# The first two steps of an attention and feed-forward kernel in another order on all engines

**Profile.** How to read it: one execution, slowest core, us unless ns; L and a number is a source line. 1 busy time by engine, 2 the same in 40 slices (tenths; PEclk the granted TensorE clock), 3 DMA queues, 4 the chain that set the end, 5 groups by cost and what they waited for, 6 DMA issues and landing times.

```text
span 309.8 us, 10744 instructions
## 1 busy us (share of the span) xinstructions
PE 282.5 (91%) x4098; PEld 211.0 (68%) x4122; DVE 265.9 (86%) x709; ACT 255.7 (83%) x336; POOL 201.2 (65%) x388
## 2 busy tenths in 40 slices
PE   7889689888899989999999989999999998889885
PEld 2778377676567857787678856787778776755453
DVE  2896869997799879996999889996999599969985
ACT  3955987869789997999899988998899879866582
POOL 7066779797676669756876677666956573571641
PEclk9999799999999999999999999999999999999999
DMA  7893240035001420052004300132003100110012
GB/s 240 251 310 130 71 138 0 2 80 162 2 2 44 149 85 0 17 169 85 0 17 125 100 29 0 45 108 87 0 19 104 54 2 17 53 37 2 0 37 68
DMA packets 19711, 22.00 MB, mean 71 GB/s; under 512 B 2144, under 2 KB 17632, under 8 KB 19424
## 3 DMA queue, kind: packets, MB, share of 16 engines
q1 hardware_dynamic: 18704, 21.06, 22.0%
q10 hardware_dynamic: 976, 0.53, 0.6%
HBM read 17.39 MB, written 4.19 MB: 70 GB/s over the span
## 4 chain that ended last, share of the span: by engine, by line
PE 66%; DVE 19%; issue 7%; ACT 7%; DVEq 0%; ACTq 0%
PE bank L668 18%; PE gv_ps L826 10%; PE ffn_ps L859 7%; PE bank L758 6%; PE bank L784 6%; DVE wraw L1508 6%; PE gv_ps L730 6%; DVE hmax L1519 4%; PE ffn_ps L848 4%; DVE stat L1367 2%; PE bank L658 2%; PE ffn_ps L865 2%; ACT h8T L1170 2%; PE bank L865 1%; PE ffn_ps L800 1%
## 5 line engine op out<-in xcount | busy, mean ns | idle before, releaser
L826 PE MATMUL gv_ps<-w_gv,z8T 128*128 128x512 bf16 x236 | 61.5, 380 | 7.5 <-issue 2.7
L1156 ACT ACTIVATE sg<-gv_ps,cg 128x1024 f32<-128x1024 f32 x32 | 35.7, 1116 | 13.0 <-PE gv_ps L826 13.0
L1165 ACT ACTIVATE h<-wraw,hq 128x1024 int16<-128x1024 f32 x31 | 35.6, 1148 | 11.4 <-DVE hq L1531 11.1
L1508 DVE SCALAR_TENSOR_TENSOR wraw<-gv_ps,cg,sg 128x1024 f32<-128x1024 f32 x32 | 40.8, 1276 | 2.7 <-ACT sg L1156 2.0
L826 PEld LDWEIGHTS gv_ps<-w_gv,z8T 128*128 128x128 bf16 x256 | 22.4, 98 | 27.0 <-issue 3.6
L1519 DVE TENSOR_REDUCE hmax<-wraw 128x1 f32<-128x1024 f32 x32 | 38.7, 1210 | 0.5
L1140 ACT ACTIVATE probs<-gv_ps 128x1024 f32<-128x1024 f32 x32 | 31.8, 1026 | 2.9 <-PE gv_ps L730 2.7
L859 PE MATMUL ffn_ps<-w_out,h8T 128*128 128x256 bf16 x232 | 30.2, 273 | 3.3 <-ACT h8T L1170 3.3
L1170 ACT ACTIVATE h8T<-ffn_ps 128x1024 bf16<-128x1024 int16 x29 | 29.6, 1019 | 2.1 <-PE ffn_ps L848 1.9
L784 PE MATMUL bank<-w_o,avT 128*128 128x256 f32 x128 | 30.3, 380 | 0.4 <-ACT avT L1183 0.4
L758 PEld LDWEIGHTS bank<-v_bd,probs 128*32 128x32 f32 (+1 forms) x1504 | 25.4, 118 | 7.3 <-DVE probs L1406 2.7
(11 more groups left out here) (183 smaller groups left out, 729.8 us busy)
## 6 DMA issues: line engine op xcount, KB each, us to landing
y_out<-wraw SPq DMA_DIRECT2D x30, 128.0 KB, 1.7
ctx_t<-ctxT SPq DMA_DIRECT2D x14, 256.0 KB, 3.3
x_t<-x SPq DMA_DIRECT2D x7, 512.0 KB, 3.9
xb<-x SPq DMA_DIRECT2D x7, 512.0 KB, 4.5
wraw<-wgvT SPq DMA_DIRECT2D x2, 1024.0 KB, 7.8
wraw<-woutT SPq DMA_DIRECT2D x1, 1024.0 KB, 12.1
x_t<-x SPq DMA_DIRECT2D x2, 256.0 KB, 2.8
xb<-x SPq DMA_DIRECT2D x2, 256.0 KB, 7.0
```

Of the source, the lines that this page charges most:

```text
L826: mm = nc.tensor.matmul(gv_ps[:, part, half, :], z8T[:, i, t * P:(t + 1) * P], w_gv8[:, i, at:at + GROUP], start=i == 0, stop=i == KC - 1)
L1156: nc.scalar.activation(sg[:, t % 2, :], gv_ps[:, 1, :, :].rearrange("p a n -> p (a n)"), ACT.Silu, scale=cg[:, t:t + 1]).then_inc(silu_rea ...
L1165: nc.scalar.activation(h8[:, t % 2, :], h_t[:, t % 2, :], ACT.Copy, scale=hq[:, t % 2:t % 2 + 1]).then_inc(h8_ready, 1)
L1508: nc.vector.scalar_tensor_tensor(out=h_t[:, b, :], in0=gv_ps[:, 0, :, :].rearrange("p a n -> p (a n)"), scalar=cg[:, t:t + 1], in1=sg[:, b ...
```

**Old kernel.**

| | us |
|---|---|
| time, median of 3 (311.23 to 314.15) | 312.5 |
| profiled execution: its own time | 311.58 |
| profiled execution: span | 309.8 |
| TensorE matmul busy | 282.5 (91%) |
| TensorE weight load busy | 211.0 (68%) |
| VectorE busy | 265.9 (86%) |
| ScalarE busy | 255.7 (83%) |
| GpSimd busy | 201.2 (65%) |

**Reference program.**

```python
def reference(x, ctx, mask, ...):
    h = layernorm(x)
    q, k, v = h @ Wq.T + bq, ctx @ Wk.T + bk, ctx @ Wv.T + bv   # 16 heads of 16
    s = clip(q k^T / 4, -50, 50); s = where(mask, s, -50)
    a = softmax(s) @ v
    d = rs * (a @ Wo.T + bo)
    x = x + layernorm(d) * ln_gamma + ln_beta
    # feed-forward, with rounded activations and weights
    z = act_quant(rmsnorm(layernorm(x)) * norm_w)      # round to +-127 of the row's maximum
    gv = z @ weight_quant(w_gv).T                      # w / mean|w| rounded to -1, 0, 1
    value, gate = split(gv)                            # 1024 each
    h = act_quant(value * silu(gate))
    return x + h @ weight_quant(w_out).T
```

**Patch.** Group 0's x gets a buffer of its own, so the load of group 1's x is issued without waiting for the norm of group 0, and that norm is applied by VectorE. The second half of |w_gv| is summed by ScalarE and rounded by VectorE in two passes; w_out is rounded by ScalarE and bounded by VectorE, both in the second step, where its sum is taken too. In the second step keys and values of group 2 come before its queries, and its norm, transposes and context split change place. Banks change with the order, and fewer filler matmuls (`busy`) stand at the start and in the first step. The matmuls of `weigh` are 32 columns wide in step 6 as in the loop. The diff, cut to its core:

```diff
+        x_first = sb("x_first", [P, LEAD, D])
...
-            return (ffn_ps, bank[1])[i]
+            return ffn_ps
+
+        def x_tile(k, t):
+            return x_first[:, t - LEAD, :] if first_group(k) else x_t[:, t, :]
...
-                sp.dma_start(x_t[:, span(k), :], x_rows(k)).then_inc(x_loaded, 16)
+                sp.dma_start(x_first[:, :, :] if first_group(k) else x_t[:, span(k), :], x_rows(k)).then_inc(first_x_loaded if first_group(k) else x_loaded, 16)
...
             load_ctx(0)
+            load_x(1)
             sp.dma_start(w_v[:, :, :], wvT.rearrange("(c p) n -> p c n", p=P)).then_inc(loaded_w[2], 16)
             load_ctx(1)
             sp.dma_start(mask_i[:, :], maskT).then_inc(loaded_mask, 16)
-            sp.wait_ge(xh_ready, nth(0, TILES, last(0)))
-            load_x(1)
...
             load_x(2)
+            sp.wait_ge(ctx_split, nth(1, KC, 1))
+            load_ctx(2)
...
-            ahead_norm(0)
-            x_norm(0)
+            n = span(0)
+            pool.wait_ge(mv1_done, nth(0, TILES, last(0)))
+            tt(ve1[:, n], mv1[:, n, 1], c_eps[:, n], ALU.add).then_inc(ve1_done, 1)
+            pool.wait_ge(ve1_done, nth(0, 1, 0))
+            tt(rstd1[:, n], ve1[:, n], c_root[:, 0, n], ALU.pow).then_inc(rstd1_done, 2)
+            pool.sem_inc(norm1_ready, 1)
+            ahead_norm(1)
+            x_norm(1)
             pool.wait_ge(bounds_ready, 1)
             tops(0)
-            ahead_norm(1)
-            x_norm(1)
...
                 feed_norm(0, 1)
-                ahead_norm(2)
-                x_norm(2)
...
                 feed_scales(0, 1)
                 clip_last(1)
+                split_ctx(2)
+                ahead_norm(2)
+                x_norm(2)
                 out_base(0, 2)
                 out_base(0, 3)
                 residual(1)
+                out_norm(1, 0)
                 split_x(2)
+                out_norm(1, 1)
                 ahead_norm(3)
-                split_ctx(2)
-                out_norm(1, 0)
-                out_norm(1, 1)
                 x_norm(3)
                 feed_norm(1, 0)
                 tops(2)
...
-                    pe.wait_ge(wsum_ready, len(parts))
+                    pe.wait_ge(wsum_ready, 1)
+                    pe.wait_ge(wsum_second_ready, 1)
...
                         pe.wait_ge(exp_done, nth(0, TILES, last(0)))
-                        pe.wait_ge(v_copied, nth(1, HALVES, 0))
...
@@ -749,7 +761,7 @@
                     elif t == 3:
                         pe.wait_ge(av_ready, nth(k, TILES, 0))
                 where = where[:, 0:2 * HPC * VS].rearrange("p (e h j) -> p e h j", e=2, h=HPC)
-                wide = SEQ if isinstance(k, int) else SEQ // 2
+                wide = SEQ if isinstance(k, int) and k != LAST - 2 else SEQ // 2
                 for h in range(HPC):
                     for c in range(KC):
                         for first in range(0, SEQ, wide):
@@ -929,7 +941,7 @@
                 nxt(weigh, 0)
 
             pe.wait_ge(idle_set, 1)
-            busy(12, ffn_ps)
+            busy(8, ffn_ps)
             pe.wait_ge(loaded_eye, 16)
             for c in range(KC):
                 x_turn(0, c, gv_bank[c])
@@ -945,67 +957,74 @@
 
             scores(0, 2)
             scores(0, 3)
-            pe.wait_ge(k_copied, nth(0, KC, 1))
-            k_project(1, 0, bank[1])
+            x_turn(1, 0, bank[0])
+            x_turn(1, 1, bank[1])
             weigh(0, 2, bank[2])
             pe.wait_ge(exp_done, nth(0, TILES, last(0)))
             weigh(0, 3, gv_bank[0])
-            x_turn(1, 0, bank[0])
-            pe.wait_ge(k_copied, nth(1, KC, 0))
-            x_turn(1, 1, bank[1])
 
             def first_step():
+                pe.wait_ge(xT_copied, nth(1, KC, 0))
+                k_project(1, 0, bank[0])
                 av_turn(0, 1, gv_bank[3])
                 output_bias()
-                pe.wait_ge(xT_copied, nth(1, KC, 0))
-                k_project(1, 1, bank[0])
                 o_project(0, 1, bank[2])
                 weight_sums((0, 1))
-                v_project(1, 0, gv_bank[1])
-                q_project(1, 0, bank[1])
-                pe.wait_ge(k_copied, nth(1, KC, 1))
+                pe.wait_ge(xT_copied, nth(1, KC, 1))
+                k_project(1, 1, bank[1])
+                q_project(1, 0, gv_bank[2])
+                pe.wait_ge(k_copied, nth(1, KC, 0))
                 q_project(1, 1, bank[0])
+                pe.wait_ge(means_ready, 1)
+                v_project(1, 0, ffn_ps)
                 pe.wait_ge(d_ready, nth(0, TILES, TILES - 1))
                 v_project(1, 1, bank[2])
                 scores(1, 0)
                 scores(1, 1)
-                busy(8, bank[1])
+                busy(2, bank[1])
+                pe.wait_ge(v_copied, nth(1, HALVES, 0))
+                z_turn(0)
                 scores(1, 2)
                 scores(1, 3)
-                busy(2, bank[1])
-                z_turn(0)
-                weight_sums((2,))
                 weigh(1, 0)
 
             def second_step():
                 weigh(1, 1, bank[0])
-                pe.wait_ge(means_ready, 2)
-                pe.wait_ge(z8T_copied, nth(0, 1, 0))
-                x_turn(2, 0, ffn_ps)
+                gate(0, 2)
                 weigh(1, 2, bank[1])
                 weigh(1, 3)
-                gate(0, 2)
+                value(0, 2)
                 av_turn(1, 0)
-                pe.wait_ge(xT_copied, nth(2, KC, 0))
-                x_turn(2, 1, ffn_ps)
-                value(0, 2)
+                gate(0, 3)
                 av_turn(1, 1)
-                gate(0, 3)
+                pe.wait_ge(z8T_copied, nth(0, 1, 0))
+                weight_sums((2,))
                 o_project(1, 0)
                 value(0, 3)
+                pe.wait_ge(means_ready, 2)
+                k_project(2, 0, ffn_ps)
+                pe.wait_ge(d_ready, nth(1, TILES, 1))
+                x_turn(2, 0, bank[2])
                 o_project(1, 1)
-                q_project(2, 0)
+                pe.wait_ge(k_copied, nth(2, KC, 0))
+                x_turn(2, 1, ffn_ps)
+                pe.wait_ge(avT_copied, nth(1, HALVES, 1))
+                k_project(2, 1, bank[1])
+                pe.wait_ge(xT_copied, nth(2, KC, 0))
+                v_project(2, 0, bank[2])
                 h_turn(0, 2)
-                q_project(2, 1)
+                pe.wait_ge(d_ready, nth(1, TILES, TILES - 1))
+                v_project(2, 1, bank[0])
+                pe.wait_ge(k_copied, nth(2, KC, 1))
+                q_project(2, 0, bank[1])
+                pe.wait_ge(v_copied, nth(2, HALVES, 0))
+                q_project(2, 1, bank[2])
                 down(0, 2)
-                k_project(2, 0)
-                k_project(2, 1)
-                v_project(2, 0)
                 h_turn(0, 3)
-                down(0, 3)
                 scores(2, 0)
                 scores(2, 1)
-                v_project(2, 1)
+                down(0, 3)
+                pe.wait_ge(v_copied, nth(2, HALVES, 1))
                 x_turn(3, 0)
                 scores(2, 2)
...
+            def gv_magnitudes():
+                act.wait_ge(loaded_wffn[1], 16)
+                act.wait_ge(pool_set, 10)
+                nc.scalar.activation(w_gv8[:, 1, :], wraw[:, 1, :], ACT.Abs, accum_out=wsum[:, 1:2]).then_inc(wsum_second_ready, 1)
...
+            def weight_round():
 
                 act.wait_ge(winv_ready, 1)
-                nc.scalar.activation(wraw[:, part, :].bitcast(I32), wraw[:, part, :], ACT.Copy, scale=winv[:, 0:1]).then_inc(wround_ready, 1)
+                nc.scalar.activation(wraw[:, 0, :].bitcast(I32), wraw[:, 0, :], ACT.Copy, scale=winv[:, 0:1]).then_inc(wround_ready, 1)
+
+            def out_round():
+
+                act.wait_ge(winv_out_ready, 1)
+                nc.scalar.activation(wraw2[:, :, :].bitcast(I32), wraw2[:, :, :], ACT.Copy, scale=winv[:, 1:2]).then_inc(out_round_ready, 1)
...
+            q_evac(0, 0, gv_bank[KC])
             w_highs(2)
-            ctx_highs(1, (0,))
-            q_evac(0, 0, gv_bank[KC])
-            ctx_highs(1, (1,))
             q_evac(0, 1, gv_bank[KC + 1])
             k_evac(0, 0)
             k_evac(0, 1)
             v_evac(0, 1, bank[2])
             exps(0, 2)
...
-            k_evac(1, 0, bank[1])
+            ctx_highs(1)
             x_evac(1, 0, bank[0])
             x_evac(1, 1, bank[1])
...
             def first_step():
+                x_highs(1)
+                gv_magnitudes()
+                k_evac(1, 0, bank[0])
                 av_evac(0, 1, gv_bank[3])
-                x_highs(1)
-                k_evac(1, 1, bank[0])
-                v_evac(1, 0, gv_bank[1])
-                weight_round(0)
-                q_evac(1, 0, bank[1])
+                k_evac(1, 1, bank[1])
+                weight_round()
+                q_evac(1, 0, gv_bank[2])
                 q_evac(1, 1, bank[0])
-                v_evac(1, 1, bank[2])
+                v_evac(1, 0, ffn_ps)
```

(118 more changed lines are left out.)

**Effect.** The kernel now needs 1.3% more time.

The changed kernel takes 315.78 us, median of 6 runs (314.67 to 316.35). The kernel before, run beside it, takes 311.53 us (309.39 to 314.15). The ratio is 1.013, 95% interval 1.0103 to 1.0157: slower by about 4.2 us. The profiled execution took 316.35 us with a span of 314.5 us.

What follows compares the result with a forecast made beforehand. From about 15 to 76 us VectorE was taken as nearest to full, with the first feed-forward matmuls waiting for it. Of 3.3 + 1 + 3.2 = 7.5 us about 3.3 us were kept: 309.2 us, range 305.5 to 312.8.

Steps and rivals of the forecast that it cites:

- The gate 3.3 us earlier: First step, VectorE before gate(0,2): idle 2.53 us and 2.8 us of work leave, 2.0 us come: 3.3 us earlier.
- The scores of group 1, for which I gave 1 us: TensorE, 2.02 us wait behind the queries: ScalarE's 1.24 us eviction of values comes later, so some 1 us won.
- I keep a little under half of 3.3 + 1 + 3.2 = 7.5 us, so about 3.3 us: Sum of gate, group 1 scores and VectorE's second-step gains, cut because they overlap and ScalarE takes some work.
- Later steps only shift: Steps after the two rewritten ones: claimed to move in time only, with no gain or loss of their own.
- The 3.2 us less work of VectorE in front of the first hidden product: Second step: passes of 1.24, 1.56 and 1.64 us become one of about 1.24 us, mostly before that product.
- The way to lose that I had named: GpSimd's 5 us more in the second step delays the third group's scores beyond the gain: about 316 us; slower 0.12.

**Why the prediction was wrong.**

I had forecast 309.2 us (305.5 to 312.8), faster; measured were 315.78 us against 311.53 us, slower by 4.2 us.

**The gate 3.3 us earlier: right.** The first feed-forward gate (half of z times w_gv, on TensorE), which had waited for the rounding of w_gv, started at 42.55 instead of 46.57 us, 4.0 us earlier. The scores of group 1, for which I gave 1 us, came 1.5 us earlier.

**The step that failed: "I keep a little under half of 3.3 + 1 + 3.2 = 7.5 us, so about 3.3 us. Later steps only shift."** It added up three gains at VectorE and ScalarE and took for granted that TensorE would do the same work in the same time. The diff cuts the filler matmuls of the first step from ten to two, and four of the twelve at the start; I left them out of the sum. The main cause of the slowdown is the lower clock of TensorE that follows: 0.50 (1.2 GHz) from about 40.3 to 50.6 us, behind a stretch of thin use, on real work. In the changed kernel 64 weighing matmuls (shares times values) took 2.07 us in front of the fall and an equal batch 3.63 us in it. The end of the second step is read from the copy of z8T of group 1, the transposed input of its feed-forward: it started at 74.81 us before and at 78.15 us in the changed kernel. With the waits filled by idle matmuls the gate stood at 42.58 us, that batch took 2.06 us, and the copy started at 74.57 us: the fall cost 3.6 us there. With the waits filled in both places where the clock fell, and the wide weighings back, the clock was at 1.00 throughout and the kernel took 313.07 us. From the other side: the kernel before, with its own order and only its fillers cut as the change cuts them, had the clock near 0.50 for some 17 us instead of 3 and took 314.65 instead of 311.38 us. The page before gave no such warning at a glance: it prints the clock as 7 tenths in one slice of 40 and 9 in all others, and says nothing of what runs at that time; the windows of one microsecond show that the fall of 3 us there was spent on fillers.

**The 3.2 us less work of VectorE in front of the first hidden product (value times silu(gate)): the passes are gone from there, but that gave nothing on top of the gate.** With the clock held, that product started at 46.67 us against 50.53 us before, 3.9 us earlier, no more than the gate's 4.0 us. Before, TensorE had finished the value half at 49.12 us, so at most 1.4 of the 3.2 us could be won there. In the new order 64 weighing matmuls of 2.06 us stand between the gate and the value half, which then finished at 46.57 us, just in front of the product. In the changed kernel it started at 49.52 us, because VectorE had waited 1.57 + 0.99 + 1.16 us for TensorE.

**The way to lose that I had named, GpSimd with 5 us more in the second step and the scores of the third group late (about 316 us): near in time by luck, not by its mechanism.** With the clock at 1.00 those scores started at 65.75 us, 1.7 us earlier than before (67.46 us). In the changed kernel they were late, at 69.32 us, but by less than the 3.6 us of the clock. GpSimd did come in later. In the changed kernel it idled 4.70 us where the norm of group 2 had stood. With the clock at 1.00 it was busy from 57 to 75 us with no pause over 0.2 us, and its last operand of z started 1.1 us later than before. With 1.1 us of its work left out there z came 0.8 us earlier, though z8T stayed where it was, behind a pause of 0.59 us on TensorE that no semaphore explains.

**What the order alone is worth: nothing by the end of the second step.** With the clock at 1.00 the 4 us of lead at the gate were 4.7 us at the second hidden product, 1.0 us at the last maximum for z and 0.2 us at z8T of group 1. By the traces VectorE takes most of it, with about 3.8 us that stand newly between those two points: the statistics of group 3 (1.37 us), the bound of w_out (1.21 us) and a pair of centrings that takes 2.14 instead of 0.87 us. The last of it goes with GpSimd's late operand. No run left VectorE's part out, so this share is read and not shown by an experiment; why the pair takes longer stays open.

**The narrower weighings in step 6: not in the sum, and they cost time.** The step took 34.30 us instead of 33.38 us from z8T to z8T, with a gap of 2.28 us on TensorE without a semaphore. With wide weighings back it took 33.33 us and the gap was gone: 0.9 us of the 4.2. With the narrow form and fillers added in the first step the same step took 34.91 us, so the price is 0.9 to 1.5 us.

**The account.** By z8T the changed kernel is 3.3 us behind at the end of the second step, 0.5 us more in the next, where the clock is 0.50 again from 78 to 81 us, and 0.9 us more in step 6. The sum of 4.7 us is the difference of the spans, 314.5 - 309.8. At full clock and with wide weighings 1.7 us remain against the kernel before. In the traces 1.2 us of this come in the step behind the second (36.11 instead of 34.88 us), where TensorE has a gap of 2.09 us without a semaphore at the entry of the loop; the kernel before has one of 0.89 us there, the changed kernel one of 0.33 us.

**What to carry to other kernels.**

A filler matmul is part of the schedule. Before a change takes some away, or moves the waits in which they stood, look at the granted clock in windows of one microsecond and at what ran in them; then count the real work that would stand at the lower level, at nearly twice its time (here 3.63 instead of 2.07 us). Work taken off one engine in front of an operation wins only up to the point where the operation's other operand is there. When an operation is moved to relieve one step, look whether its engine has anything else to do where it stood: here GpSimd idled 4.70 us in that place and was full where the norm went. And look at what stands newly in front of the last wait of the step: VectorE's 3.8 us there ate most of what it had won. And a form that needs twice the instructions for the same work, in code that runs once, is to be judged by the start of the next step, not by its own busy time.

**What the runs showed of the hardware.**

The gap in step 6 of the changed kernel stands just behind 192 of the short matmuls: 128 in 1.37 us and 64 in 0.77 us, each with its weight load. In the other two kernels with narrow weighings in that step, which is written out, it stands among them, behind 176 and 181. It was 2.28, 2.40 and 2.41 us long in these three, and absent in the five with wide ones, the kernel before among them. In the loop, where all kernels have the narrow form in every turn, the later turns have no such gap (steps of 33.50 us from z8T to z8T).

The queue that loads instructions (q8 on the page) says more; the starts of its loads are read from the packets in the traces. In the three kernels with the gap a load of 16 KB starts at 216.48, 214.60 and 217.79 us, and TensorE goes on at 218.87, 216.92 and 220.09 us, 2.3 to 2.4 us later each time. At the first turn of the loop it is the same: loads start at 75.17 to 75.40 us in the kernel before and in the three with fillers added in the first step, and their gaps of 0.89, 1.34, 2.09 and 2.02 us end 2.3 to 2.6 us later. The other four have loads at that place too, with gaps of at most 0.88 us, so a load does not always bring one. Between 107.83 and 212.63 us, in the later turns of the loop, the kernel before has no load in this queue, and no such gap. The five with wide weighings have a load in step 6 too, and no gap. That TensorE waits in these gaps for its own code, where it has used up its instructions faster than they came, fits all this, but no run measured it alone. The Trainium skill, page "Runtime: NRT & Kernel Launch", section "Instruction fetch mechanics", says that a long kernel is streamed in blocks while it runs and that this is mostly hidden; if the gaps are of this kind they are an exception to it, at 0.89 to 2.41 us each.

The clock is not a fixed cost of a program either. With the old fillers put back into the new order, executions of the same kernel ran from 311.61 to 318.28 us, against 310.41 to 312.99 us for the kernel before beside it. The executions of the kernel before sort by their mean granted clock: of the 30 beside the experiments the nine at 1.00 took 310.25 to 311.42 us, the 18 at 0.994 or 0.995 took 310.86 to 312.29 us, and the three at 0.989 took 312.99 to 314.30 us.
